# Batches of eight slices in place of four, in a ring of three: a two-layer graph kernel on one Trainium2 core

## The chip, the core and the metric

The program runs on one core of one Trainium2 chip. Its time is the device time in microseconds of one execution, taken as the median of three runs. A core has five engines that run their own instruction streams and meet through semaphores: TensorE (PE in the profile; its weight loads are PEld), VectorE (DVE), ScalarE (ACT), GpSimd (POOL) and SyncE (SP). SP and POOL issue the transfers between the main memory and the on-chip memory of 128 partitions. TensorE accumulates in eight banks of its own, of 512 float32 a partition.

## The reference

Two layers of a graph network over 8192 nodes with 128 features. `adj` is a dense 8192 x 8192 float32 matrix.

```python
def reference(x, adj, L0_gnn_h, L1_gnn_W, L1_gnn_b):
    x = _layernorm(x + 0.9 * (adj @ x) + 0.1 * L0_gnn_h)
    d = jnp.sum(adj, axis=1)
    s = 1.0 / (jnp.sqrt(d) + 1e-08)
    laplacian = adj * s[:, None] * s[None, :]
    return _layernorm(x + laplacian @ (x @ L1_gnn_W + L1_gnn_b))
```

(The two layer functions of the source are written out here in place; the row sums `d` are those of the same matrix.)

## The kernel before

Both layers are a product of the whole matrix with a tall one, so the 256 MB of `adj` are read twice. The kernel cuts the matrix into visits: one visit is 512 output rows against all 8192 columns, and there are 16 of the first layer (FIRST) and 16 of the second (LAST). A visit is made of eight chunks of 1024 columns, a chunk of eight slices of 128 columns. Each slice is a 128 x 512 tile that TensorE streams against 128 x 128 weights into the visit's bank of accumulators.

To keep float32 accuracy, every number is split into a high part, which TensorE's format holds exactly, and a low part, which is what remains. A slice takes three matmuls: the high part of `adj` with the low and with the high part of x (or of y in the second layer), and the low part of `adj` with the high part of x.

The unit of work is a batch of BATCH = 4 slices; a chunk is two batches (PER_CHUNK) and the whole program 512 (`TOTAL`). `plan` writes out the order of visits and chunks by hand, and all engines walk through the same numbered list of batches:

- SP: `load_adj(n)` at L277 brings batch n (4 x 512 float32 a partition, 1 MB) into slot n % RING of `adj_in`; RING is 8. The first RING loads are sent at the start. After that SP waits until the low parts of batch n have been multiplied (`multiplied`) and sends the load of n + RING into the slot that this frees. x is loaded by chunks at L281, on the same queue.
- ACT: `heighten(n)` at L457 casts the batch into one of HIGHS = 3 places, `high`. It waits for the load, and for the batch that had the place, whose high part must have been used by TensorE and by VectorE.
- DVE: `lower(n)` at L320 subtracts the high part from the batch and writes the low part over it, in the same slot of the ring (`low` and `adj_in` are the same memory).
- PE: `highs(n)` (L648), two matmuls a slice, and then `lows(n - 1)` (L657), one matmul a slice. So the low part of a batch is multiplied after the high part of the next one.

Beside this, at a fixed number of batches after a visit's end, each engine does the rest of that visit in steps: a copy out of the bank (EVACUATE), transposes back to rows (TO_ROWS, L666), adding x and h, row sums, statistics, normalising (NORMALISE, L488) and the split of the new y (HIGH_Y, L499, and LOW_Y); the second layer's visits have steps of the same kind (LAST_EVACUATE to LAST_STORE). POOL loads h and stores and loads the partial results. The constants at the top of the file are these distances, counted in batches. SPACING keeps the steps of the first visits apart, since four visits run interleaved at the start while x is still coming (`new_x`, `prepare` with L440 to L449, `sum_x`, `low_of_x`).

The ring takes 64 KB a partition and the high places 24 KB.

Of the kernel before, what the change touches and what calls it, by code (L numbers as in the profile page):

```python
# [14 lines left out]
TILES = ROWS // P  # L15
CHUNK = 1024
SLICES = CHUNK // P
BATCH = 4
PER_CHUNK = SLICES // BATCH
RING = 8  # L20
HIGHS = 3
LN_EPS = 1e-5
OVERFLOW_MARGIN = 1e-8
ALPHA = 0.1

EVACUATE = 3
TO_ROWS = 3
ADD_X = 5  # L30
LAST_COLUMN = 7
ADD_H = 8
STATS = 8
DEVIATION = 10
SCALES = 11
NORMALISE = 13
HIGH_Y = 13
LOW_Y = 14
STORE_PART = 14
LOAD_PARTS = 4  # L40
SPACING = 12


LAST_EVACUATE = 3
LAST_DENSE = 4
LAST_ADD = 5
LAST_STATS = 5
LAST_DEVIATION = 8
LAST_SCALES = 9
LAST_NORMALISE = 11  # L50
LAST_STORE = 12

FIRST, LAST = range(2)
BANKS = 6
# [41 lines left out]
def bass_adj_resnorm(nc, x, adj, h, w, b, out):  # L96
# [16 lines left out]
    first_end = end_batch[ended[FIRST][-1]]  # L113
    END = TOTAL + LAST_STORE + 1


    begin_last = dict(enumerate(end_batch))
    for u, v in zip(ended[FIRST], ended[FIRST][1:]):
        begin_last[v] = max(end_batch[v], begin_last[u] + SPACING)

    def due(kind, n, stage):

        return [rank[v] for v in ended[kind] if begin_last[v] + stage == n]

    def place(v):
        return 2 * visits[v][1] + visits[v][2]
# [5 lines left out]
    def new_x(n):  # L132

        c = n // (GROUP * PER_CHUNK) + 1
        return c if n % (GROUP * PER_CHUNK) == 0 and c < CHUNKS else None
# [3 lines left out]
    with ExitStack() as ctx:  # L139
        def sb(name, shape, dt=F32):  # L140
            return ctx.enter_context(nc.sbuf_tensor(name, shape, dt))
# [4 lines left out]
        def sem(name):  # L146
            return ctx.enter_context(nc.semaphore(name))
# [6 lines left out]
        x_bytes = CHUNKS * SLICES * 2 * F * 4  # L154
        ring_bytes = RING * BATCH * ROWS * 4
        at = (nc.sbuf_base + 31) // 32 * 32
# [3 lines left out]
        x_raw = nc.alloc_sbuf_tensor_at("x_raw", [P, CHUNKS, SLICES, F], F32, offset=at)  # L160
        adj_in = nc.alloc_sbuf_tensor_at("adj_in", [P, RING, BATCH, ROWS], F32, offset=at + y_bytes)
        low = nc.alloc_sbuf_tensor_at("low", [P, RING, BATCH, ROWS], F32R, offset=at + y_bytes)
        x_split = nc.alloc_sbuf_tensor_at("x_split", [P, CHUNKS * SLICES, 2, F], F32R, offset=x_at)
# [6 lines left out]

        high = [sb(f"high{t}", [P, BATCH, ROWS], F32R) for t in range(HIGHS)]
        x_sum = sb("x_sum", [P, 2, SLICES])
# [43 lines left out]

        adj_loaded = [sem(f"adj_loaded{s}") for s in range(RING)]
        x_loaded = [sem(f"x_loaded{c}") for c in range(CHUNKS)]
# [54 lines left out]
        @block.sync  # L273
        def _(sp):
            def load_adj(n):
                v, c, k = batches[n]
                sp.dma_start(adj_in[:, n % RING, :, :],  # L277
                             adj[place(v), c][:, k * BATCH:(k + 1) * BATCH, :]).then_inc(adj_loaded[n % RING], 16)

            def load_x(c):  # L280
                sp.dma_start(x_raw[:, c, :, :], x[c]).then_inc(x_loaded[c], 16)  # L281

            load_x(0)
            for n in range(4):
                load_adj(n)
            load_x(1)
            for n in range(4, RING):
                load_adj(n)

            sp.dma_start(w_sb[0:F - 1, :], w[0:F - 1, :]).then_inc(const_loaded, 16)  # L290
            sp.dma_start(w_sb[F - 1:F, :], b.rearrange("(a n) -> a n", a=1)).then_inc(const_loaded, 16)
            sp.wait_ge(w_last_zero, 1)
            sp.dma_start(w_last[0:F - 1, :], w[F - 1:F, :].to_broadcast((F - 1, F))).then_inc(const_loaded, 16)
            for n in range(TOTAL):
                if n + RING < TOTAL:
                    sp.wait_ge(multiplied, n + 1)
                    load_adj(n + RING)
                if new_x(n) and new_x(n) + 1 < CHUNKS:
                    load_x(new_x(n) + 1)
            for t in range(2):  # L300
                sp.wait_ge(out_stored[t], 16 * (BLOCKS // 2))

        @block.vector
        def _(dve):
# [12 lines left out]
            def lower(n):  # L317
                t = n % RING
                dve.wait_ge(high_ready, n + 1)
                nc.vector.tensor_tensor(low[:, t, :, :], adj_in[:, t, :, :],  # L320
                                        high[n % HIGHS][:, :, :].bitcast(F32), ALU.subtract).then_inc(low_ready, 1)

            def add_x(e):

                _, i, half = visits[ended[FIRST][e]]
                parts = x_of(i)[:, half * TILES:(half + 1) * TILES, :, 0:F - 1]
                to = nat[:, :, 0:F - 1]
                dve.wait_ge(nat_ready, e + 1)
                nc.vector.tensor_tensor(to, to, parts[:, :, 0, :].bitcast(F32), ALU.add).then_inc(x_high_added, 1)
                dve.wait_ge(x_high_added, e + 1)  # L330
                nc.vector.tensor_tensor(to, to, parts[:, :, 1, :].bitcast(F32), ALU.add).then_inc(x_added, 1)
# [14 lines left out]
            def moments(of, to, bn_done, done, k):  # L346
                for t in range(TILES):
                    last = nc.vector.bn_stats(bn[:, t, :], of[:, t, :])  # L348
                last.then_inc(bn_done, 1)
                dve.wait_ge(bn_done, k + 1)  # L350
                for t in range(TILES):
                    last = nc.vector.bn_aggr(to[:, t, :], bn[:, t, :])
                last.then_inc(done, 1)
# [48 lines left out]
            def beside(n):  # L402
                for e in due(FIRST, n, ADD_X):
                    add_x(e)
                for e in due(FIRST, n, ADD_H):
                    add_h(e)
                for e in due(FIRST, n, STATS):
                    dve.wait_ge(pre_ready, e + 1)
                    moments(nat, meanvar, bn_ready, stats_ready, e)
                for e in due(FIRST, n, SCALES):  # L410
                    scales(e)
                for e in due(FIRST, n, LOW_Y):
                    low_of_y(e)
                if n == first_end:
                    mix_weights()
                for f in due(LAST, n, LAST_ADD):
                    last_add(f)
                for f in due(LAST, n, LAST_STATS):
                    last_moments(f)
                for f in due(LAST, n, LAST_SCALES):  # L420
                    last_scales(f)
# [15 lines left out]
        def _(act):  # L437
# [13 lines left out]
            def heighten(n):  # L451
                t = n % RING
                act.wait_ge(adj_loaded[t], 16 * (n // RING + 1))
                if n >= HIGHS:
                    act.wait_ge(highs_used, n - HIGHS + 1)
                    act.wait_ge(low_ready, n - HIGHS + 1)
                nc.scalar.copy(high[n % HIGHS][:, :, :], adj_in[:, t, :, :]).then_inc(high_ready, 1)  # L457

# [75 lines left out]
            def beside(n):  # L534
                for e in due(FIRST, n, EVACUATE):
                    copy_sums(e)
                for e in due(FIRST, n, LAST_COLUMN):
                    last_column(e)
                for e in due(FIRST, n, DEVIATION):
                    deviation(e)  # L540
                for e in due(FIRST, n, NORMALISE):
                    normalise(e)
                for e in due(FIRST, n, HIGH_Y):
                    high_of_y(e)
                for f in due(LAST, n, LAST_EVACUATE):
                    copy_last(f)
                for f in due(LAST, n, LAST_DEVIATION):
                    last_deviation(f)
                for f in due(LAST, n, LAST_NORMALISE):
                    last_normalise(f)  # L550
# [14 lines left out]
        def _(pool):  # L565
# [24 lines left out]
            def beside(n):  # L590

                for e in due(FIRST, n, ADD_H + 1):
                    if e < BLOCKS - 1:
                        load_h(e + 1)
                for e in due(FIRST, n, STORE_PART):
                    store_part(e)
                if n == first_end + LOAD_PARTS:
                    for f in range(PARTS):
                        load_part(f)
                for f in due(LAST, n, LAST_ADD + 1):  # L600
                    if f + PARTS < BLOCKS:
                        load_part(f + PARTS)
                for f in due(LAST, n, LAST_STORE):
                    store_out(f)
# [17 lines left out]
        def _(pe):  # L622
# [58 lines left out]
            def beside(n):  # L681
                for e in due(FIRST, n, TO_ROWS):
                    to_rows(e)
                for f in due(LAST, n, LAST_DENSE):
                    last_dense(f)
# [39 lines left out]
```

## Time and profile before

| | |
|---|---|
| median of three runs | 1447.77 us (1446.69 to 1448.66) |
| the profiled execution's own time | 1447.62 us |
| its span, first to last instruction | 1444.4 us |
| mean granted clock of TensorE | 0.996 of full speed |
| busy: TensorE, VectorE, ScalarE | 1419.6, 1276.1, 1115.8 us |
| moved by DMA | 559.05 MB, mean 387 GB/s |

The span is the time between the first and the last instruction of the profiled execution; its own time is a few microseconds longer. A busy time is the time in which an engine had an instruction at work; an engine that waits on a semaphore is not busy. In the groups by line, each has its count, its busy time, the mean duration of one instruction in ns, and the idle time of the engine just before, with what ended that wait. "To landing" is the time from the issue of a transfer to its completion.

### The profile page before, as it was taken

What the parts mean: (1) busy time and instruction counts of PE and PEld (TensorE: products, weight loads), DVE (VectorE), ACT (ScalarE), POOL (GpSimd) and SP (SyncE); (2) the same over time, 40 slices, a digit from 0 to 9 for tenths busy, and PEclk for the clock granted to TensorE, in tenths of its full rate; (3) what the DMA queues carried; (4) which work ended last, traced back from release to release, by engine and by line L of the source; (5) the groups of instructions that cost most, each with busy time, mean ns of one, the idle gap of its engine ahead of it and who ended that gap; (6) DMA issues with size and microseconds to landing.
All of it is one profiled execution on the core that took longest, in us unless ns stands there. A gap on an engine that the chain in (4) does not pass through costs nothing.

```text
span 1444.4 us, 16417 instructions
## 1 busy us (share of the span) xinstructions
PE 1419.6 (98%) x6336; PEld 1175.7 (81%) x6336; DVE 1276.1 (88%) x1066; ACT 1115.8 (77%) x1075; POOL 35.8 (2%) x73
## 2 busy tenths in 40 slices
PE   6999999999999999999999999999999999999997
PEld 4788888888888888888888888888888888888886
DVE  6899989999999999999999888988888889888885
ACT  6888788888888887878777777777777777777774
POOL 0000000000000000000000000000000000000000
PEclk9999999999999999999999999999999999999999
DMA  8999999999999999999999999999999999999993
GB/s 339 420 420 420 414 383 398 397 404 394 390 385 398 407 399 393 385 407 397 384 411 409 371 395 394 388 385 392 387 393 387 405 392 386 384 389 388 381 391 119
DMA packets 80335, 559.05 MB, mean 387 GB/s; under 512 B 9347, under 2 KB 9602, under 8 KB 14722
## 3 DMA queue, kind: packets, MB, share of 16 engines
q1 hardware_dynamic: 75138, 541.23, 94.6%
q0 software_dynamic: 5120, 16.78, 3.1%
q8 instruction: 50, 0.82, 0.2%
q14 instruction: 27, 0.22, 0.0%
HBM read 549.58 MB, written 8.39 MB: 386 GB/s over the span
## 4 chain that ended last, share of the span: by engine, by line
PE 96%; issue 2%; DMA 1%; ACT 1%; SPq 0%; DVE 0%; POOLq 0%; POOL 0%; ACTq 0%
PE acc L648 63%; PE acc L657 32%; DMA x_raw<-in_x_dram 1%; PE nat L677 0%; PE nat L666 0%; PE side L677 0%; ACT high L457 0%; ACT x_raw L444 0%; SPq L277 0%; DVE x_sum L307 0%; ACT normed L530 0%; POOLq L139 0%; POOL out_dram L588 0%; SPq L281 0%; ACT x_shift L440 0%
## 5 line engine op out<-in xcount | busy, mean ns | idle before, releaser
L320 DVE TENSOR_TENSOR low<-adj_in,high 128x2048 fp32r<-128x2048 f32 x512 | 1150.2, 2286 | 89.6 <-ACT high L457 88.8
L457 ACT CAST high<-adj_in 128x2048 fp32r<-128x2048 f32 x512 | 976.5, 1916 | 303.7 <-PE acc L648 272.3
L648 PE MATMUL acc<-high,x_split 128*128 128x512 f32 x2304 | 573.3, 391 | 14.6 <-ACT high L457 14.6
L648 PEld LDWEIGHTS acc<-high,x_split 128*128 128x128 f32 x2304 | 432.7, 188 | 105.0 <-issue 11.2
L648 PE MATMUL acc<-high,y_split 128*128 128x512 f32 x1792 | 444.2, 390 | 0.0
L648 PEld LDWEIGHTS acc<-high,y_split 128*128 128x128 f32 x1792 | 335.2, 188 | 68.9
L657 PE MATMUL acc<-low,x_split 128*128 128x512 f32 x1152 | 308.9, 390 | 0.7 <-DVE low L320 0.7
L657 PEld LDWEIGHTS acc<-low,x_split 128*128 128x128 f32 x1152 | 216.7, 188 | 46.4 <-DVE low L320 1.1
L657 PE MATMUL acc<-low,y_split 128*128 128x512 f32 x896 | 239.5, 389 | 0.0
L657 PEld LDWEIGHTS acc<-low,y_split 128*128 128x128 f32 x896 | 168.2, 188 | 35.0
L385 DVE TENSOR_TENSOR side<-side,part_in 128x512 f32<-128x512 f32 x8 | 5.6, 699 | 28.2 <-PE side L677 28.2
L385 DVE TENSOR_TENSOR nat<-nat,part_in 128x512 f32<-128x512 f32 x8 | 5.6, 700 | 23.7 <-PE nat L677 23.7
L488 ACT ACTIVATE normed<-nat,shift,scale 128x128 f32<-128x128 f32 x64 | 24.0, 455 | 0.0
L569 POOL DMA_DIRECT2D h_in<-in_L_gnn_h_dram x16 | 8.7, 546 | 530.2 <-DVE nat L338 529.8
L348 DVE BATCH_NORM_STATS2 bn<-nat 128x6 f32<-128x128 f32 x96 | 21.3, 283 | 0.3
L444 ACT ACTIVATE x_raw<-x_raw,x_shift 128x127 f32<-128x127 f32 x64 | 19.6, 389 | 0.3
L499 ACT ACTIVATE y_split<-normed,dinv_square 128x127 fp32r<-128x127 f32 x56 | 17.9, 391 | 0.5
L584 POOL DMA_DIRECT2D part_in<-part_scratch x16 | 8.6, 541 | 388.7 <-DVE nat L385 220.2
L314 DVE TENSOR_TENSOR x_split<-x_raw,x_split 128x1024 fp32r<-128x1024 f32 x8 | 9.8, 1225 | 8.8 <-ACT x_split L449 8.8
L588 POOL DMA_DIRECT2D out_dram<-normed x16 | 8.7, 544 | 294.6 <-ACT normed L530 294.6
L370 DVE SCALAR_TENSOR_TENSOR y_split<-normed,dinv_square,y_split 128x127 fp32r<-128x127 f32 x56 | 15.8, 346 | 0.0
L471 ACT ACTIVATE side<-nat 128x127 f32<-128x127 f32 x64 | 15.4, 287 | 0.5
(54 smaller groups left out, 246.1 us busy)
## 6 DMA issues: line engine op xcount, KB each, us to landing
adj_in<-in_adj_dram SPq DMA_DIRECT2D x512, 1024.0 KB, 7.1
x_raw<-in_x_dram SPq DMA_DIRECT2D x8, 512.0 KB, 10.0
h_in<-in_L_gnn_h_dram POOLq DMA_DIRECT2D x16, 256.0 KB, 6.3
part_scratch<-normed POOLq DMA_DIRECT2D x16, 256.0 KB, 7.0
part_in<-part_scratch POOLq DMA_DIRECT2D x16, 256.0 KB, 5.3
out_dram<-normed POOLq DMA_DIRECT2D x16, 256.0 KB, 6.9
w_sb<-in_L_gnn_W_dram SPq DMA_DIRECT2D x1, 63.5 KB
w_last<-in_L_gnn_W_dram SPq DMA_DIRECT2D x1, 63.5 KB
```

The costliest lines, as they stand in the source:

```text
L314: nc.vector.tensor_tensor(split[:, :, 1, :], x_raw[:, c, :, :], split[:, :, 0, :].bitcast(F32), ALU.subtract).then_inc(x_low, 1)
L320: nc.vector.tensor_tensor(low[:, t, :, :], adj_in[:, t, :, :], high[n % HIGHS][:, :, :].bitcast(F32), ALU.subtract).then_inc(low_ready, 1)
L348: last = nc.vector.bn_stats(bn[:, t, :], of[:, t, :])
L370: nc.vector.scalar_tensor_tensor(y[:, t, 1, 0:F - 1], normed[:, t, 0:F - 1], dinv_square[:, d:d + 1], y[:, t, 0, 0:F - 1].bitcast(F32), AL ...
L385: nc.vector.tensor_tensor(to, to, part_in[f % PARTS][:, :, :], ALU.add).then_inc(last_added, 1)
L444: last = nc.scalar.activation(x_raw[:, c, s, 0:F - 1], x_raw[:, c, s, 0:F - 1], ACT.Identity, bias=x_shift[:, c % 2, s:s + 1])
L457: nc.scalar.copy(high[n % HIGHS][:, :, :], adj_in[:, t, :, :]).then_inc(high_ready, 1)
L471: last = nc.scalar.activation(side[:, t * F:(t + 1) * F - 1], nat[:, t, 0:F - 1], ACT.Copy, scale=-1.0, accum_out=nat[:, t, F - 1:F])
L488: last = nc.scalar.activation(normed[:, t, :], nat[:, t, :], ACT.Identity, bias=shift[:, t:t + 1], scale=scale[:, t:t + 1])
L499: nc.scalar.activation(y[:, t, 0:F - 1], normed[:, t, 0:F - 1], ACT.Copy, scale=dinv_square[:, d:d + 1])
L648: last = nc.tensor.matmul(to, split[:, k * BATCH + s, u, :], high[n % HIGHS][:, s, :], start=begins and s == 0 and u == 1, stop=False)
L657: last = nc.tensor.matmul(to, split[:, k * BATCH + s, 0, :], low[:, t, s, :], start=False, stop=ends and s == BATCH - 1)
```

## The change

A batch is made of eight slices. One load is then 2 MB (4096 float32 a partition), one cast and one subtraction cover 4096 elements a partition, a chunk is one batch, and the program has 256 batches. The ring has three slots of 16 KB a partition (48 KB together), and there are two places for the high parts in place of three (32 KB). The distances of the steps are counted in the new batches, at about half the old numbers, rounded up where they were odd. At the start, two loads of 2 MB are sent between the first two chunks of x, and one behind them. The order of the work on each engine, the waits and the matmuls themselves stay as they are.

```diff
-BATCH = 4
+BATCH = 8
 PER_CHUNK = SLICES // BATCH
-RING = 8
-HIGHS = 3
+RING = 3
+HIGHS = 2
...
-EVACUATE = 3
-TO_ROWS = 3
-ADD_X = 5
-LAST_COLUMN = 7
-ADD_H = 8
-STATS = 8
-DEVIATION = 10
-SCALES = 11
-NORMALISE = 13
-HIGH_Y = 13
-LOW_Y = 14
-STORE_PART = 14
-LOAD_PARTS = 4
-SPACING = 12
...
+EVACUATE = 2
+TO_ROWS = 2
+ADD_X = 3
+LAST_COLUMN = 4
+ADD_H = 4
+STATS = 4
+DEVIATION = 5
+SCALES = 6
+NORMALISE = 7
+HIGH_Y = 7
+LOW_Y = 7
+STORE_PART = 7
+LOAD_PARTS = 2
+SPACING = 6
...
             load_x(0)
-            for n in range(4):
+            for n in range(2):
                 load_adj(n)
             load_x(1)
-            for n in range(4, RING):
+            for n in range(2, RING):
                 load_adj(n)
```

The second layer's distances go from 3, 4, 5, 5, 8, 9, 11, 12 (LAST_EVACUATE to LAST_STORE) to 2, 2, 3, 3, 4, 5, 6, 6.

## Rows read from the trace of the kernel before

**Rows 1.** The page: busy time of each engine, and the chain by line.

```profile
PE 1419.6 (98%) x6336; PEld 1175.7 (81%) x6336; DVE 1276.1 (88%) x1066; ACT 1115.8 (77%) x1075; POOL 35.8 (2%) x73
...
PE acc L648 63%; PE acc L657 32%; DMA x_raw<-in_x_dram 1%; PE nat L677 0%; PE nat L666 0%; PE side L677 0%; ACT high L457 0%; ACT x_raw L444 0%; SPq L277 0%; DVE x_sum L307 0%; ACT normed L530 0%; POOLq L139 0%; POOL out_dram L588 0%; SPq L281 0%; ACT x_shift L440 0%
```

**Rows 2.** Stretches: length, busy time (count) by engine, granted clock, DMA share, GB/s.

```profile
300.00:700.00 400.00, 400.00 (x1786) 331.03 (x1786) 375.61 (x383) 324.48 (x375) 11.71 (x22) 1.00 1.00 396
```

**Rows 3.** Groups by line: busy us, mean ns, idle before and releasers.

```profile
L320 DVE TENSOR_TENSOR low<-adj_in,high 128x2048 fp32r<-128x2048 f32 x512 | 1150.2, 2286 | 89.6 <-ACT high L457 88.8
L457 ACT CAST high<-adj_in 128x2048 fp32r<-128x2048 f32 x512 | 976.5, 1916 | 303.7 <-PE acc L648 272.3 <-issue 17.0 <-DMA adj_in<-in_adj_dram 12.3
...
L314 DVE TENSOR_TENSOR x_split<-x_raw,x_split 128x1024 fp32r<-128x1024 f32 x8 | 9.8, 1225 | 8.8 <-ACT x_split L449 8.8
...
L449 ACT CAST x_split<-x_raw 128x1024 fp32r<-128x1024 f32 x8 | 8.4, 1052 | 0.3
```

**Rows 4.** Timeline of a steady stretch, TensorE: start, duration.

```profile
606.88 1.98 PE L648 MATMUL acc<-high,x_split 128*128 128x512 f32 x8
...
609.60 1.98 PE L648 MATMUL acc<-high,x_split 128*128 128x512 f32 x8
```

**Rows 5.** Waits of SP's queue: total us, times, longest.

```profile
SPq L277 <- PE acc L657: 1209.6, 502, 4.0
```

**Rows 6.** To landing: `adj` loads, all; the first eight; the last five; x.

```profile
DMA to landing us min/median/max: 5.0/7.1/21.1
...
DMA to landing us min/median/max: 5.6/13.8/21.1
...
DMA to landing us min/median/max: 5.0/5.4/6.1
...
DMA to landing us min/median/max: 3.6/10.0/13.2
```

**Rows 7.** Stretches with the rate of the transfers in the last column.

```profile
11.00:14.00 3.00, 2.72 (x7) 2.17 (x8) 2.29 (x1) 3.00 (x3) 0.00 (x0) 1.00 1.03 434
...
1000.00:1400.00 400.00, 400.00 (x1802) 332.44 (x1801) 344.46 (x244) 298.33 (x227) 8.66 (x16) 1.00 1.00 390
...
1.00:2.00 1.00, 0.00 (x0) 0.00 (x0) 0.00 (x0) 0.00 (x0) 0.66 (x4) 1.00 0.50 70
```

**Rows 8.** TensorE where it idled, timeline; and the granted clock of one stretch.

```profile
11.28 5.26 PE L648 MATMUL acc<-high,x_split 128*128 128x512 f32 x16 [11.28 <-ACT high L457]
16.38 1.07 PE L657 MATMUL acc<-low,x_split 128*128 128x512 f32 x4
...
23.20 2.78 PE L648 MATMUL acc<-high,x_split 128*128 128x512 f32 x8 [2.06 <-ACT high L457]
25.77 1.91 PE L657 MATMUL acc<-low,x_split 128*128 128x512 f32 x4
27.48 2.16 PE L648 MATMUL acc<-high,x_split 128*128 128x512 f32 x8
...
48.17 2.11 PE L648 MATMUL acc<-high,x_split 128*128 128x512 f32 x8 [1.31 <-ACT high L457]
...
24.40:27.80 3.40, 3.40 (x9) 2.67 (x9) 3.40 (x3) 3.40 (x3) 0.00 (x0) 0.50 0.33 132
```

**Rows 9.** Groups by line of the side work.

```profile
L488 ACT ACTIVATE normed<-nat,shift,scale 128x128 f32<-128x128 f32 x64 | 24.0, 455 | 0.0
...
L444 ACT ACTIVATE x_raw<-x_raw,x_shift 128x127 f32<-128x127 f32 x64 | 19.6, 389 | 0.3
L499 ACT ACTIVATE y_split<-normed,dinv_square 128x127 fp32r<-128x127 f32 x56 | 17.9, 391 | 0.5
```

**Rows 10.** Timeline of the start.

```profile
1.19 1.91 SPq L277 DMA_DIRECT2D adj_in<-in_adj_dram  x4
...
9.24 5.50 ACT L457 CAST high<-adj_in 128x2048 fp32r<-128x2048 f32 x3
```

**Rows 11.** Timeline of the end: the copy after the last matmul.

```profile
1433.78 0.59 ACT L509 COPY acc_sb<-acc 128x512 f32<-128x512 f32 x1 [8.01 <-PE acc L657]
```

More of the change, by code:

```diff
@@ L24 @@
 ALPHA = 0.1
-EVACUATE = 3
-TO_ROWS = 3
-ADD_X = 5
-LAST_COLUMN = 7
-ADD_H = 8
-STATS = 8
-DEVIATION = 10
-SCALES = 11
-NORMALISE = 13
-HIGH_Y = 13
-LOW_Y = 14
-STORE_PART = 14
-LOAD_PARTS = 4
-SPACING = 12
[L44 to L51, printed above, removed]
+EVACUATE = 2
[12 more added lines that the diff above has]
+SPACING = 6
+LAST_EVACUATE = 2
+LAST_DENSE = 2
+LAST_ADD = 3
+LAST_STATS = 3
+LAST_DEVIATION = 4
+LAST_SCALES = 5
+LAST_NORMALISE = 6
+LAST_STORE = 6
 FIRST, LAST = range(2)
```

## The prediction

> **What bounds the kernel now.** I read the page's busy table and chain first. TensorE is busy 98% of the span, and of the chain that ended last 95% lies in its two matmul lines, L648 (high parts, 63%) and L657 (low parts, 32%) [rows 1]. The table of stretches says the same of the middle: TensorE 400.00 of 400 us at granted clock 1.00, with the DMA engines' share also at 1.00 and 396 GB/s [rows 2]. So two resources look full. Which of them gives way is seen in the groups by line: ScalarE's cast L457 stood idle 303.7 us, 272.3 of it for a place in `high` that TensorE still read, and only 12.3 us for a load [rows 3]. Loads come early; TensorE sets the pace. That pace is read from the timeline: the high-part matmuls of successive batches start at 606.88 and 609.60, and so on through the stretch, so a batch of four slices costs 2.72 us, 1.81 us of it for eight high matmuls and 0.91 for four low ones in proportion [rows 4].
>
> Why loads come early is the ring. SP sends load n+8 only when the low matmuls of batch n are done; its queue's waits are on L657 [rows 5]. TensorE's order is high(n+1), low(n), high(n+2), low(n+1) and so on. From the end of low(n) to the start of high(n+8) TensorE has low(n+1) to low(n+6) and high(n+2) to high(n+7), six batches, 16.3 us. In that time a load must land (median 7.1 us [rows 6]) and be cast (1.92 us [rows 3]): 9.0 us of 16.3. The reader should keep this sum, slot release to next use, for it is what the change alters.
>
> **The change, part by part.**
>
> *The ring.* Three slots of eight slices. Load n+3 is sent at the end of low(n), and TensorE may do high(n+2) and low(n+1), one batch, before it needs batch n+3. One batch of eight slices is 24 matmuls, 2 x 2.72 = 5.44 us. So the cover falls from 16.3 us to 5.44 us, while what must fit in it grows with the transfer.
>
> *The load of 2 MB.* No row shows one. A load of 1 MB takes 5.0 us at the least and 5.4 in the median of the last five, which have the least behind them [rows 6]. The further 1.05 MB (1024 KB) takes 2.4 us at 434 GB/s (the best stretch) to 2.7 at 390 [rows 7]. As SP will have at most one load ahead of it under way, I take 5.2 + 2.6 = 7.8 us; below 7.2 it can't well be, since 0.5 MB alone took 3.6 us from an empty queue [rows 6] and another 1.57 MB needs 3.6 at 434 GB/s. The upper bound is two 1 MB loads one after the other, 10.0 us. The Trainium skill, in "DMA: Bandwidth & Descriptors", section "Anatomy of one DMA", fits a GpSimd-issued transfer as 2.0 us plus its bytes over 436 GB/s, which I estimate at 6.8 us for this load and 4.4 for one of 1 MB; the trace has 5.0 to 5.4 for the latter from SP, and with 6.8 the forecast below would be some 2275 us.
>
> *The cast.* 1024 elements took 1.052 us (L449) and 2048 took 1.916 [rows 3], so each further 1024 costs 0.864, and 4096 cost 1.916 + 1.728 = 3.64 us. This doubles the time between landing and first matmul. Likewise the low part: 1.225 and 2.286 give 2.286 + 2 x 1.061 = 4.41 us. Low parts are not on the path: low(n) comes only after the next batch's 16 high matmuls, over 3.6 us later, and in the pattern below over 9 us after its cast.
>
> *The round trip.* End of low(n), load 7.8, cast 3.64, then high(n+3) and low(n+2), 5.44, and three hand-overs between engines, which I take at 0.05 each: 17.0 us. It ends at the end of low(n+2): **two batches** per round trip, not three, since low(n+2) stands behind high(n+3). TensorE works 10.9 us of the 17.0 and idles 6.1 us. The chains of odd and even batches run independently, so the idle time may fall in one piece or two. At the start two loads are queued together, so a pair of batches should run close together and leave one gap of about 6 us.
>
> *The clock.* The kernel before has two places where TensorE idled. After 2.06 us idle the granted clock was 0.50 from 24.4 to 27.8, that is 1.2 instead of 2.4 GHz; the three groups that ran there took 2.78, 1.91 and 2.16 us against 1.98, 1.07 and 1.98 at the full clock, 1.8 us more in sum. At the first matmuls, after a long idle time, the low group began 5.10 us after the high one instead of the 3.63 that 16 matmuls take, 1.5 us more [rows 8]. A gap of 6 us should bring this every time, at the low end of the two since the clock falls during the gap and only its return costs: 1.55 us, between 0 and 1.8. It falls on the first batch of the pair, whose chain it lengthens. If the gap is split in two, each chain has one such cost of its own, and the pair takes as long.
>
> So a pair of batches takes 17.0 + 1.55, about 18.6 us, against 10.9 before.
>
> *HIGHS from three to two.* The cast of n+3 needs high(n+1) and its low part done; both lie before the load is even sent. Nothing here. Without that cover it would cost up to a cast, 3.64 us.
>
> *The side work and its steps.* The longest pieces on ScalarE are a visit's normalising and high part of y, 4 x 0.455 + 4 x 0.391, 3.4 us, and an x chunk's, 8 x 0.389 and a cast of 1.05, 4.2 us [rows 3, 9]; on TensorE a visit adds four transposes. ScalarE is busy 3.64 of each 9.3 us, and the second cast of a pair has until the first batch's 24 matmuls end, 5.44 + 1.55 less its own 3.64, 3.35 us, which takes the first piece; pieces after the second cast, x's among them, have the gap. The queues move with it: GpSimd's h, part and output transfers keep their count, and SP's seven later x loads go behind a load, 1.25 us of transfer that the idle DMA engines take up. Cost: about nothing, or 16 x 2 x 1 us at the worst, with the cover gone. The halved count of casts and subtractions saves their fixed part (1.916 - 2 x 0.864, 0.19 us each), on engines that have time to spare: nothing.
>
> *Start and end.* Loads 0 and 1 are now 2 MB. Load 0 was sent at 1.19 and took 5.6 us [rows 6, 10]; with another 1 MB it lands near 9.3, just when ScalarE is done with x at 9.24 [rows 10]. Cast to 13.0; 16 high matmuls with the slow clock, 5.1, to 18.1; high(1), 3.63, and low(0), 1.81, to 23.6. From here 127 pairs to the end of low(254): 127 x 18.6 = 2362, so 2385.8. low(255), 1.8, follows at once: 2387.6. The tail after the last matmul is unchanged, 1444.4 - 1433.8, 10.6 us [rows 11]: span 2398. The profiled execution took 1447.62, 3.2 us more than its span, so **2400 us**. Its own time is 0.15 us below the median of the three runs (1447.77), so no correction.
>
> **The rivals.**
>
> *The clock stays up.* If the gaps were too short or too well spread to lower it, the pair takes 17.0 us: 23.6 + 2159 + 1.8 + 10.6 + 3.2 = 2200 us. Against it: 2.06 us idle were enough once; for it: 1.31 us idle at 46.9 cost nothing that the next group shows (2.11 us) [rows 8].
>
> *The lone load is slower than its bytes.* With little queued behind it a load may not reach the rate that eight queued ones do. At 10.0 us the pair takes 20.8: 39.2 + 127 x 20.8 = 2680 us. For it: the first load of all was slow to gather speed, 70 GB/s in the second microsecond of the span [rows 7]. Against it: the last five loads landed in 5.0 to 6.1 us with the queue running out.
>
> *Not slower: the ring still covers the load.* The single mechanism is load plus cast within one batch's matmuls. It decides at load + 3.64 + 0.1 = 5.44, a landing time of 1.7 us; half the bytes never took less than 5.0 [rows 6]. Then TensorE would run through: 23.6 + 254 x 5.44 + 1.8 + 10.6 + 3.2 = 1421 us, 27 faster by the early stalls saved. The Trainium skill's same page, section "Bandwidth", has larger transfers closer to the peak rate (78% at 1 MB, 97% at 16 MB), which speaks for this side; but a better rate shortens only the 2.6 us of the second megabyte, and here the wait is from release to landing.
>
> **How the numbers follow.** The forecast as worked out, 78%; clock stays up, 10%; slow lone load, 10%; not slower, 2%, half of it within 0.2% of before, which is about what this kernel's measurement can tell from no change. The likeliest case has its own range: landing 7.2 with a clock cost of 1.3 gives 17.7 a pair, 2290; landing 8.4 (5.6 + 2.8) with 1.8 gives 19.4, 2500, and the side work at its worst 2540. Reaching to the case of the full clock, the range is 2200 to 2540; what lies above is the slow load. Chances: faster 0.01, same 0.01, slower 0.98.
>
> **What would show it.** In the profile after: TensorE busy near 60%; its idle time put to ScalarE's cast L457, and the cast's idle time to the loads, not to TensorE; loads landing near 7.8 us; casts 3.64 and low parts 4.41 us; high matmuls starting in pairs 18.6 us apart with a gap of 6 us; granted clock below 1.00 through the span; DMA near 225 GB/s (537 MB in 2.4 ms). The prediction is wrong if three batches fit a round trip (about 5.7 us a batch), if loads land outside 7.2 to 8.4 us, or if the clock is 1.00.

## The result and the profile after

The changed kernel takes 2519.82 us (median of four runs, 2518.88 to 2528.28) against 1447.46 of before: a ratio of 1.742, 95% interval 1.738 to 1.746. The forecast was 2400 us in a range of 2200 to 2540.

The page of the changed kernel: busy time by engine, granted clock in 40 slices, the chain that ended last by engine and by line, the costliest groups, and the loads.

```profile
span 2518.6 us, 15266 instructions
PE 1731.2 (69%) x6336; PEld 1370.0 (54%) x6336; DVE 1263.6 (50%) x810; ACT 1073.2 (43%) x819; POOL 35.9 (1%) x73
...
PEclk8888788878887788878887888878888788878887
...
PE 40%; DMA 40%; ACT 18%; issue 2%; POOLq 0%; POOL 0%; SPq 0%; ACTq 0%
DMA adj_in<-in_adj_dram 40%; PE acc L648 31%; ACT high L457 18%; PE acc L657 9%; ACT normed L530 0%; POOLq L139 0%; POOL out_dram L588 0%; SPq L281 0%; ACTq L456 0%
...
L320 DVE TENSOR_TENSOR low<-adj_in,high 128x4096 fp32r<-128x4096 f32 x256 | 1132.6, 4424 | 1228.0 <-ACT high L457 1227.9
L457 ACT CAST high<-adj_in 128x4096 fp32r<-128x4096 f32 x256 | 924.2, 3610 | 1412.3 <-DMA adj_in<-in_adj_dram 1412.3
L648 PE MATMUL acc<-high,x_split 128*128 128x512 f32 x2304 | 708.8, 472 | 451.5 <-ACT high L457 451.5
...
adj_in<-in_adj_dram SPq DMA_DIRECT2D x256, 2048.0 KB, 7.9
```

Where the chain was 95% matmuls [rows 1], it is now a closed loop of three parts: load 40%, TensorE 40%, cast 18%. The cast's idle time, which ended with TensorE in 272.3 of 303.7 us [rows 3], ends with a load in all of its 1412.3. TensorE's mean high matmul rose from 391 to 472 ns: that is the duration of the matmul itself and not a wait, and with it the mean granted clock fell from 0.996 to 0.825. The group's line before was:

```profile
L648 PE MATMUL acc<-high,x_split 128*128 128x512 f32 x2304 | 573.3, 391 | 14.6 <-ACT high L457 14.6
```

One pair of batches in the timeline, and the batch before it (start, duration, and the idle time before):

```profile
1500.51 6.52 PE L648 MATMUL acc<-high,y_split 128*128 128x512 f32 x16 [5.40 <-ACT high L457]
...
1506.87 2.00 PE L657 MATMUL acc<-low,y_split 128*128 128x512 f32 x8
...
1508.70 3.79 PE L648 MATMUL acc<-high,y_split 128*128 128x512 f32 x16
1508.89 24.26 SPq L277 DMA_DIRECT2D adj_in<-in_adj_dram  x4
...
1512.33 1.98 PE L657 MATMUL acc<-low,y_split 128*128 128x512 f32 x8
1516.56 3.60 ACT L457 CAST high<-adj_in 128x4096 fp32r<-128x4096 f32 x1 [8.39 <-DMA adj_in<-in_adj_dram]
...
1520.31 5.23 PE L648 MATMUL acc<-high,y_split 128*128 128x512 f32 x16 [6.01 <-ACT high L457]
1522.00 3.62 ACT L457 CAST high<-adj_in 128x4096 fp32r<-128x4096 f32 x1 [1.84 <-DMA adj_in<-in_adj_dram]
...
1525.38 1.98 PE L657 MATMUL acc<-low,y_split 128*128 128x512 f32 x8
...
1527.19 3.79 PE L648 MATMUL acc<-high,y_split 128*128 128x512 f32 x16
```

Read it as a trip. The low matmuls that started at 1506.87 end at 1508.87, so a slot is free, and its load is sent at 1508.89; it lands and the cast starts at 1516.56; TensorE starts at 1520.31, after 6.01 us idle; the 16 high matmuls hold it until 1525.38, 5.07 us where the group at 1508.70 took 3.63; 8 low matmuls follow, and the next slot is free when they end, at 1527.36. TensorE has nothing else: the second batch of the pair, at 1527.19, runs straight on, and then it is idle again.

Four stretches of this pair, behind one of the batch before it (length, busy time and count by engine, granted clock, DMA share, GB/s):

```profile
1500.51:1506.63 6.12, 6.12 (x15) 4.80 (x16) 6.05 (x10) 2.68 (x1) 0.54 (x1) 0.54 0.08 35
1506.63:1514.30 7.67, 7.67 (x34) 6.01 (x32) 4.57 (x4) 1.54 (x5) 0.00 (x0) 1.00 0.67 244
1514.30:1520.31 6.01, 0.00 (x1) 0.03 (x1) 0.11 (x1) 3.60 (x1) 0.00 (x0) 0.67 1.00 393
1520.31:1525.16 4.85, 4.85 (x16) 3.89 (x17) 4.56 (x3) 3.16 (x1) 0.00 (x0) 0.70 0.12 51
1525.16:1533.00 7.84, 7.64 (x34) 6.00 (x32) 4.43 (x1) 1.87 (x5) 0.55 (x1) 1.00 0.61 209
```

The clock falls to its lower level in the gap, while TensorE stands idle (mean 0.67; from 1517 to 1523 it is 0.50, that is 1.2 GHz), comes back during the first batch (mean 0.70) and is full for the rest. What this costs is not fixed: the batch before came after a shorter gap, 5.40 us, and its high matmuls took longer, 6.36 us to the start of its low ones at 1506.87, at a mean clock of 0.54.

Over the whole trace there are 127 such pairs, 19.54 us apart on average (from the first gapped group at 37.08 to the last at 2498.50), with a gap of 6.01 us and 5.93 us from the first batch's start to its low matmuls.

### The profile page after: what moved, and what is told of

Read it like the earlier page. It is cut to its first block, busy times and chain, and to the rows that moved or that the text cites. A ratio compares the mean times of both kernels' runs of the same rounds, so it can differ in the third digit from the quotient of the medians.

```text
span 2518.6 us, 15266 instructions
## 1 busy us (share of the span) xinstructions
PE 1731.2 (69%) x6336; PEld 1370.0 (54%) x6336; DVE 1263.6 (50%) x810; ACT 1073.2 (43%) x819; POOL 35.9 (1%) x73
## 4 chain that ended last, share of the span: by engine, by line
PE 40%; DMA 40%; ACT 18%; issue 2%; POOLq 0%; POOL 0%; SPq 0%; ACTq 0%
DMA adj_in<-in_adj_dram 40%; PE acc L648 31%; ACT high L457 18%; PE acc L657 9%; ACT normed L530 0%; POOLq L139 0%; POOL out_dram L588 0%; SPq L281 0%; ACTq L456 0%
## 5 line engine op out<-in xcount | busy, mean ns | idle before, releaser
L320 DVE TENSOR_TENSOR low<-adj_in,high 128x4096 fp32r<-128x4096 f32 x256 | 1132.6, 4424 | 1228.0 <-ACT high L457 1227.9
L457 ACT CAST high<-adj_in 128x4096 fp32r<-128x4096 f32 x256 | 924.2, 3610 | 1412.3 <-DMA adj_in<-in_adj_dram 1412.3
L648 PE MATMUL acc<-high,x_split 128*128 128x512 f32 x2304 | 708.8, 472 | 451.5 <-ACT high L457 451.5
L648 PEld LDWEIGHTS acc<-high,x_split 128*128 128x128 f32 x2304 | 537.4, 238 | 607.3 <-ACT high L457 406.4
L648 PE MATMUL acc<-high,y_split 128*128 128x512 f32 x1792 | 557.3, 476 | 326.5 <-ACT high L457 326.5
L648 PEld LDWEIGHTS acc<-high,y_split 128*128 128x128 f32 x1792 | 424.5, 241 | 445.9 <-issue 346.1
L657 PE MATMUL acc<-low,x_split 128*128 128x512 f32 x1152 | 285.3, 390 | 0.0
L657 PE MATMUL acc<-low,y_split 128*128 128x512 f32 x896 | 221.9, 390 | 0.0
L499 ACT ACTIVATE y_split<-normed,dinv_square 128x127 fp32r<-128x127 f32 x56 | 17.9, 391 | 0.5
L519 ACT ACTIVATE std<-acc,eps_all 128x1 f32<-128x1 f32 x64 | 11.4, 260 | 5.8 <-DVE acc L352 5.8
L509 ACT COPY acc_sb<-acc 128x512 f32<-128x512 f32 x16 | 9.3, 581 | 9.7 <-PE acc L657 9.7
```

What stands on the lines that cost most here:

```text
L499: nc.scalar.activation(y[:, t, 0:F - 1], normed[:, t, 0:F - 1], ACT.Copy, scale=dinv_square[:, d:d + 1])
L509: nc.scalar.copy(last_acc[f % 2][:, :], acc[bank(v)][:, :]).then_inc(last_copied, 1)
L519: last = nc.scalar.activation(std[:, t:t + 1], last_meanvar(f)[:, t, 1:2], ACT.Sqrt, bias=eps_all[:, d:d + 1])
L648: last = nc.tensor.matmul(to, split[:, k * BATCH + s, u, :], high[n % HIGHS][:, s, :], start=begins and s == 0 and u == 1, stop=False)
L657: last = nc.tensor.matmul(to, split[:, k * BATCH + s, 0, :], low[:, t, s, :], start=False, stop=ends and s == BATCH - 1)
```

## The experiments

Theory A is the prediction's: a trip from a slot's release through load, cast and matmuls to the next release that depends on it, shared by two batches, with the slow clock as a term. Theory B is the plain rival: batches of 2 MB are slow in themselves. Other rivals are named with their runs.

**e1, the order of the low matmuls.**

```diff
                 highs(n)
-                if n > 0:
-                    lows(n - 1)
+                lows(n)
                 beside(n)
-            lows(TOTAL - 1)
```

> Changed kernel with one edit: TensorE does low(n) right behind high(n), not behind high(n+1). Nothing is left out. Theory A (the round trip from a slot's release to the next release on the same slot, two batches long, sets the time): now three batches share a trip of load 7.9 + cast 3.6 + low part 4.4 (longer than the 16 high matmuls, 3.65) + 8 low matmuls 1.8 + 0.2 = 17.9 us, 6.0 us a batch; 256 x 6.0 + 40 = about 1575 us (1540 to 1640), clock near 1.00. Theory B (the size: each batch pays for its 2 MB load and its long cast whatever the order): about 2500 us.

Measured: 1640.54 us, ratio 1.134 (1.128 to 1.140), clock 0.994. With the same ring, the same loads and the same casts, 880 us of the 1072 us lost are back, because three batches now share a trip. B falls. The time is 65 us above A's figure, just past the end of A's range. The low matmuls now wait for their subtraction, as A's sum has it (4.4 us in place of 3.65), and the next high matmuls for their cast (timeline, this kernel):

```profile
1012.40 3.88 PE L648 MATMUL acc<-high,y_split 128*128 128x512 f32 x16 [0.32 <-ACT high L457]
...
1016.77 2.14 PE L657 MATMUL acc<-low,y_split 128*128 128x512 f32 x8 [0.49 <-DVE low L320]
...
1019.57 3.89 PE L648 MATMUL acc<-high,y_split 128*128 128x512 f32 x16 [0.66 <-ACT high L457]
```

The wait for the subtraction is therefore not what the trip costs more. Averaged over the trips of batches 20 to 249 the trip takes 18.8 us where 17.9 was expected: 0.4 us of the difference lies in the landing (8.3 on average, though 7.9 in the median), 0.3 in the eight low matmuls, which take 2.08 us to the end of the last, and the other 0.2 in the waits between the engines.

**e2, a fourth slot.**

```diff
-RING = 3
+RING = 4
...
-        y_bytes = YC * SLICES * 2 * F * 4
+        y_bytes = (YC - 1) * SLICES * 2 * F * 4
...
-            return y_split[:, c * SLICES:(c + 1) * SLICES, :, :] if c < YC else x_of(0)
+            k = 0 if c == YC - 1 else c
+            return y_split[:, k * SLICES:(k + 1) * SLICES, :, :] if c < YC else x_of(0)
...
```

(Not shown are the smaller place for y itself, and a wait by which TensorE starts the second layer only when all of y is there. e3 has the same wait and is not slower than the changed kernel.)

> Changed kernel with a ring of four slots. To make room, y of chunk 6 is stored over y of chunk 0, so the second layer uses the y of chunk 6 in both places and its output is not the reference's; the work is the same. Theory A: a trip of 7.9 + 3.6 + 5.44 + 0.2 = 17.1 us is shared by three batches, 5.7 us each; 256 x 5.7 + 40 = about 1500 us, clock near 1.00. Theory B (size): about 2500 us.

Measured: 1592.23 us, ratio 1.100 (1.095 to 1.105), clock 0.994. A second independent way to put three batches on a trip gives nearly the same gain. It is 92 us above A's figure: (1588 - 40) / 256 is 6.05 us a batch where 5.7 was expected. Two loads are now under way together, and their landing has risen to a median of 8.2 us, with some up to 11.1 (loads issued between 100 and 1500 us):

```profile
DMA to landing us min/median/max: 7.4/8.2/11.1
```

Averaged over the trips of batches 20 to 249 the trip takes 18.3 us where 17.1 was expected: the landing has 0.5 us of the difference (8.4 on average), the waits between load, cast and TensorE 0.3 (0.5 in place of 0.2), and the low matmuls 0.2, since the last of eight ends 1.98 us after the first starts and the sum has 1.8. The small rest stays open.

**e3, a third place for the high parts.** The room is made as in e2.

```diff
-HIGHS = 2
+HIGHS = 3
```

> Changed kernel with three places for the high parts again; room is made as in the ring of four (y of chunk 6 stored over y of chunk 0, the output is not the reference's). Theory A: the casts wait for loads alone, so no change, 2520 us within 0.5%. Rival (the second place's loss makes casts late): up to a cast of 3.6 us less in each of 127 pairs, down to 2060 us.

Measured: 2508.61 us, 0.4% below the changed kernel. The loss of the third place costs nothing that matters; the rival falls.

**e4 and e9, the clock.**

```diff
-BANKS = 6
+BANKS = 5
...
+        spare = psum("spare", [P, ROWS])
...
                 bank_free(n)
+                if n >= 3 and n % 2 == 1:
+                    for _ in range(34):
+                        nc.tensor.matmul(spare[:, 0:P], ident[:, :], ident[:, :], start=True, stop=True)
                 pe.wait_ge(high_ready, n + 1)
```

> Changed kernel in which TensorE does 34 transposes' worth of idle work (128 x 128 identity by itself into a spare bank, some 5 us) ahead of its wait for every odd batch; the accumulators take turns in five banks in place of six to make the room. The idle work's results are used nowhere. Theory A with the clock as a term of its own on the path: granted clock near 1.00, the first batch of a pair loses its 2.3 us, 127 x 17.25 + 41 = about 2230 us. Rival (the slow clock costs nothing, since the batch would have waited for its load anyway): 2520 us.

Measured: 2418.47 us, clock 0.999: a miss by both accounts. The trace shows why (timeline, e4):

```profile
1509.24 7.76 PE L648 MATMUL spare<-ident 128*128 128x128 f32 x68
1510.70 3.60 ACT L458 CAST high<-adj_in 128x4096 fp32r<-128x4096 f32 x1 [8.27 <-DMA adj_in<-in_adj_dram]
...
1516.75 3.90 PE L652 MATMUL acc<-high,y_split 128*128 128x512 f32 x16
```

The idle work was sized wrongly. It held TensorE until 1516.75 while the cast had ended at 1514.3. So the run was made again with 22 pieces (`range(22)`):

> As the run before with idle work ahead of every odd batch, but 22 pieces in place of 34. The trace of that run showed 7.8 us of idle work (each product ran as two matmuls of 114 ns) in a gap of 6.1, so it stood in the way itself, after the cast had ended; 22 take 5.0 us and end about 1 us before the cast. Theory A with the clock as a term of its own: granted clock near 1.00 and the pair's first 16 matmuls back at 3.65 us, 127 x 17.25 + 41 = about 2230 us (2200 to 2270). Rival (the slow clock costs nothing beside the load): 2500 us.

Measured: 2312.78 us, clock 0.991. That is 43 us above the end of A's range, and 187 below the rival's figure. In its timeline:

```profile
1521.83 5.08 PE L648 MATMUL spare<-ident 128*128 128x128 f32 x44
...
1526.66 3.90 PE L652 MATMUL acc<-high,y_split 128*128 128x512 f32 x16
1530.00 3.62 ACT L458 CAST high<-adj_in 128x4096 fp32r<-128x4096 f32 x1 [3.17 <-DMA adj_in<-in_adj_dram]
...
1530.40 1.98 PE L661 MATMUL acc<-low,y_split 128*128 128x512 f32 x8
...
1533.77 3.88 PE L652 MATMUL acc<-high,y_split 128*128 128x512 f32 x16 [1.40 <-ACT high L458]
```

The first batch's high matmuls are back at 3.74 us here, 3.84 on average over the 127 pairs, from 5.93; so the clock is a real term, and the rival that it costs nothing falls. But a pair came down by 1.65 us only, from 19.54 to 17.89, not by 2.28. The first batch's own trip shows where the rest went: its high matmuls take 2.09 us less, but its load lands 0.30 us later (8.16 against 7.86 on average) and 0.16 us more pass between its cast and its matmuls (0.26 against 0.10). The last line shows what else is new: the second batch of the pair, which ran straight on in the changed kernel, now waits for its own cast, 0.66 us on average. Its cast had been done 1.9 us on average before TensorE came to it, so the slow first batch had covered its trip; now neither trip has much to spare (0.3 us on average between cast and matmuls in each). Why the loads land later was not tried.

**e5 and e6, small batches in small rings.** The kernel before with RING = 6, and with RING = 3 (its first loads sent as two and one):

```diff
-RING = 8
+RING = 6
```

> Kernel before (batches of four slices) with six slots of 1 MB, the same 6 MB as the changed kernel's three slots of 2 MB. Theory A: a slot's cover is four batches of 2.72, 10.9 us, against a landing of about 7 and a cast of 1.9 us: loads still come in time, 1447 us within 1%, a few late loads more. Rival (the bytes held in the ring decide): near 2500 us.

> Kernel before (batches of four slices, 1 MB loads) with three slots. Theory A: a trip of 5.1 + 1.9 + 2.72 + 0.2 = 9.9 us for two batches, and the slow clock on a part of them, 0 to 2.7 us more: 256 x 9.9 + 30 = 2565 up to 3250 us, most likely near 3100, slower than with 2 MB loads. Theory B (size of the batch): not slower than some 1600 us.

Measured: with six slots 1459.13 us, ratio 1.009 (1.007 to 1.010); with three, 3116.01 us, ratio 2.153 (2.149 to 2.158), clock 0.785. The 6 MB of the changed kernel's ring are enough when cut into six pieces. Three slots are ruinous with small loads too, and more so: the landing has a part that doesn't shrink with the load (5.1 us for 1 MB against 7.9 for 2 MB), and it is paid once for every two batches of half the size. The slow clock has its part in it: in the average pair, 12.1 us, the first batch's eight high matmuls take 3.43 us in place of 1.81. In the timeline of e6 two pairs of four-slice batches stand 12.3 us apart:

```profile
1509.83 3.78 PE L648 MATMUL acc<-high,x_split 128*128 128x512 f32 x8 [4.32 <-ACT high L457]
1513.41 1.79 PE L657 MATMUL acc<-low,x_split 128*128 128x512 f32 x4
...
1522.09 3.52 PE L648 MATMUL acc<-high,x_split 128*128 128x512 f32 x8 [4.13 <-ACT high L457]
```

So with this order on TensorE the number of slots decides the loss, and at three slots the larger batch even loses less. With six slots the margin is used up, though: ScalarE's cast now waits mostly for loads, where it had waited for TensorE (e5, waits of the cast's line: us, times):

```profile
  DMA adj_in<-in_adj_dram: 301.8, 362
  PE acc L648: 8.4, 6
```

**e7, the load and the cast in halves.**

```diff
+HALF = BATCH // 2
...
-                sp.dma_start(adj_in[:, n % RING, :, :],
-                             adj[place(v), c][:, k * BATCH:(k + 1) * BATCH, :]).then_inc(adj_loaded[n % RING], 16)
+                for j in range(2):
+                    sp.dma_start(adj_in[:, n % RING, j * HALF:(j + 1) * HALF, :],
+                                 adj[place(v), c][:, k * BATCH + j * HALF:k * BATCH + (j + 1) * HALF, :]).then_inc(
+                                     adj_loaded[n % RING][j], 16)
...
-                nc.scalar.copy(high[n % HIGHS][:, :, :], adj_in[:, t, :, :]).then_inc(high_ready, 1)
+                for j in range(2):
+                    act.wait_ge(adj_loaded[t][j], 16 * (n // RING + 1))
+                    last = nc.scalar.copy(high[n % HIGHS][:, j * HALF:(j + 1) * HALF, :],
+                                          adj_in[:, t, j * HALF:(j + 1) * HALF, :])
+                last.then_inc(high_ready, 1)
```

> Changed kernel whose 2 MB load is sent as two loads of 1 MB and cast in two halves, each as its half lands; ring, order and low parts as they are. Nothing is left out. Theory A (landing and cast lie end to end on the path): only the second half's cast, 1.9 us in place of 3.6, stands behind the landing: 1.7 us less in each of 127 pairs, about 2305 us. Rival (the loads alone set the pace): 2520 us.

Measured: 2215.06 us, clock 0.893, 90 us better than A's figure. A pair takes 17.16 us, 2.38 less. 1.7 of it is the half cast that now runs beside the load, as expected. The second half lands 7.73 us after the first half's load is sent, another 0.13 less. The gap fell with both from 6.01 to 4.15 us, and the first batch's high matmuls from 5.93 to 5.40: 0.53 us from the clock, which I had not counted. Two lines of its timeline show the half casts, the first one done before the second half lands:

```profile
1505.78 1.90 ACT L461 CAST high<-adj_in 128x2048 fp32r<-128x2048 f32 x1 [6.95 <-DMA adj_in<-in_adj_dram]
1508.18 1.90 ACT L461 CAST high<-adj_in 128x2048 fp32r<-128x2048 f32 x1 [0.50 <-DMA adj_in<-in_adj_dram]
...
1510.22 5.51 PE L654 MATMUL acc<-high,y_split 128*128 128x512 f32 x16 [4.07 <-ACT high L461]
```

**e8, halves and the low matmuls at once.** The edits of e1 and e7 together, and the subtraction in halves too, with TensorE waiting for each half.

> Changed kernel with the half loads and half casts, half low parts too, and low(n) right behind high(n). Nothing is left out. Theory A: trip of 7.9 + 1.9 + 1.8 + 1.8 + 0.2 = 13.6 us for three batches, 4.5 us a batch, under the 5.44 of TensorE's matmuls: TensorE sets the pace again, 256 x 5.44 + 25 + 14 = about 1435 us (1425 to 1460), beside 1447 of before. Theory B (size): over 2000 us.

Measured: 1462.22 us, ratio 1.011 (1.009 to 1.013), clock 0.998, 2 us past the end of A's range and 27 above its figure. Three slots of 2 MB run at TensorE's pace when the trip is shortened and shared by three batches. It doesn't beat the kernel before. The page says why: TensorE is busy 98% again, and the chain has 10% of loads left.

```profile
PE 1426.8 (98%) x6336; PEld 1172.3 (80%) x6336; DVE 1285.8 (88%) x1066; ACT 1117.9 (77%) x1075; POOL 35.8 (2%) x73
...
PE 82%; DMA 10%; ACT 3%; DVE 2%; SPq 2%; issue 2%; POOLq 0%; POOL 0%; ACTq 0%
```

No experiment points to a version below 1447 us: where loads come in time, the 6144 matmuls of the product set the time.

## Why the prediction was right, and where its sum was off

The direction and the mechanism were right, and the time fell in the range, 120 us above the forecast. Term by term, for a pair (measured: averages over the trips of the pairs' first batches, from the end of the low matmuls that free the slot to the end of those that free the next):

| term | predicted us | measured us |
|---|---|---|
| landing of 2 MB | 7.8 | 7.86 |
| cast of 4096 elements | 3.64 | 3.60 |
| 24 matmuls at the full clock, to the end of the last | 5.44 | 5.63 (3.65 and 1.98) |
| slow clock on the first batch | 1.55 | 2.28 (5.93 less 3.65) |
| hand-overs | 0.15 | 0.15 (0.03, 0.02 and 0.10) |
| a pair | 18.6 | 19.5 |

- **The round trip of two batches** held: 127 pairs, a gap of 6.01 us where 6.1 was forecast, in one piece. e1 and e2 broke the "two" in two ways, and 880 to 930 us came back.
- **The load's and the cast's prices** held to 0.1 us, and e7 showed that they lie end to end: half the cast out of the way took more than its 1.7 us off.
- **The clock is the mis-sized term.** The prediction put it at 1.55 us, at the low end of the two places where the trace of before had shown it (1.5 and 1.8 us [rows 8]), on the argument that the clock falls in the gap and only its return costs. The return costs more: 2.28 us on average, between 1.4 and 3.0 over the pairs. 127 x 0.73 is 93 of the 120 us. 2.28 lies outside the bounds that the prediction gave this term, 0 to 1.8. That the total still fell in the range is in part luck: the range also had room for a landing of 8.4 us and for 40 us of side work, and neither came. Taking the gross price for the net one would be a mistake of another kind: keeping the clock up brought back 1.65 us a pair (e9).
- **The end of the low matmuls** makes most of the other 27 us. The sum took eight of them at their share of the pace, 1.81 us; the slot is free, and its load is sent, only when the last one has ended, 1.98 us after the first starts. 127 x 0.17 is 22 us. The hand-overs, taken at 0.05 us each without a row, came to the 0.15 us that was assumed; the start adds 1.8 us.
- **The start** was late by 1.8 us: load 0 landed at 10.8, not 9.3 (its cast starts there). x before it was late as well, its sum began at 5.11 and not at 4.33 as before; why was not tried.
- **HIGHS and the side work** cost nothing, as forecast. e3 shows the first. For the side work the trips do: the cast of a pair's first batch starts 0.02 us after its load has landed, in every pair, so ScalarE was never late for it.
- **The rivals.** The clock did not stay up. The lone load was not slower than its bytes. That the ring still covers the load was far off: cover 5.44 us, need 11.5. The Trainium skill's fit ("DMA: Bandwidth & Descriptors", section "Anatomy of one DMA"), by which I had estimated 6.8 us for 2 MB, is 1.1 us below the 7.9 us that loads from SP took here.

Of what was to be seen in the profile, TensorE's busy share was named too low (near 60%, seen 69%): the slow clock makes the same work count as longer busy time, and the prediction's own terms, 10.9 + 1.55 of 18.6 us, give 67%.

## What to carry to other kernels

A ring is as deep as the work between a slot's release and its next use, not as its bytes: write out the consumer's order, count the batches from release to next use, and compare their time with landing plus preparation. Here making the pieces twice as large and the slots less than half as many cut that cover from 16.3 to 5.4 us, and the same 6 MB cut six ways lost 1%. Where the consumer lags (the low matmuls one batch behind), the lag costs a slot; taking it out was worth nearly as much as a slot here (880 us in e1, 928 in e2).

## What the runs showed of the hardware that was not expected

- After a gap of 6 us TensorE's first 16 matmuls took from 5.06 to 6.63 us instead of 3.65, and differently from pair to pair; after 4.2 us (e7) mostly 5.3 to 5.4. The price of a gap isn't one number, and the longer gap isn't always the dearer one.
- A product of a 128 x 128 float32 matrix by another runs as two matmuls in the records (22 products, 44 matmuls, 5.08 us), 0.23 us for a product of 128 columns, more than the 0.227 of a 512-column matmul of the kernel's own, whose operands are fp32r (5.44 / 24).
- A load from SP with little else under way took 5.1 us for 1 MB (e6, median) and 7.9 us for 2 MB: an estimate from these two is 2.8 us for each further megabyte, 375 GB/s, and 2.3 us that don't depend on the size.
